# Eight of the second attention's sixteen probability blocks in one fp32 product, with new orders of work

### What does this kernel compute?

```python
x = L0_attn_x                                    # 4 x 512 x 256, fp32
x = x + 0.5 * ffn(layernorm(x))                  # router over 32 experts, top 8, silu(g) * u, down
x = x + attn(layernorm(x))
x = x + 0.5 * ffn(layernorm(x))
...
def attn(x):                                     # 16 heads of 16, 4 key heads, rope
    scores = einsum('bhqd,bhkd->bhqk', q, k) / sqrt(16)
    p = softmax(where(causal, scores, min))
    return einsum('bhqk,bhkd->bhqd', p, v) @ Wproj
```

### Which lines change?

Eight of the sixteen blocks of the second attention, those of the key tiles C0 and O1, are named in a list IN_ONE. For them ScalarE writes the exponential once, in fp32; VectorE makes no remainder; and TensorE multiplies V, read as fp32, with the fp32 probabilities in one product. A wait is chosen by block, and the lists of steps of all four engines are laid anew, over the whole kernel. A semaphore for remainders on GpSimd is added and not used in these lists. At the start the first transposes stand behind thirteen warming products (fifteen before), ScalarE takes the first transposed tile before the second third of the first weights, and two warming products stand later.

```diff
@@ the start of PE_ORDER
-    ("warm", 11), ("warm", 12), ("warm", 13), ("warm", 14), ("turn", "1", 0), ("turn", "1", 1), ("warm", 15), ("warm", 16), ("part", 0), ("warm", 17),
-    ("logits", 0), ("part", 1), ("part up",), ("G", 0), ("U", 0), ("spread", 0), ("G", 1), ("U", 1), ("G", 2), ("D", 0), ("U", 2), ("G", 3), ("U", 3),
+    ("warm", 11), ("warm", 12), ("turn", "1", 0), ("warm", 13), ("warm", 14), ("turn", "1", 1), ("part", 0), ("logits", 0), ("part up",),
+    ("warm", 15), ("part", 1), ("warm", 16), ("G", 0), ("spread", 0), ("U", 0), ("warm", 17), ("G", 1), ("U", 1), ("G", 2), ("U", 2), ("D", 0),
...
@@ the remainders of the second attention in DVE_ORDER
-    ("s", 2, 10), ("up", 2), ("s", 2, 11), ("s", 2, 12), ("lo", 2, 0, 0), ("s", 2, 13), ("h lo", 1), ("lo", 2, 0, 1), ("s", 2, 14), ("lo", 2, 0, 2),
-    ("lo", 2, 0, 3), ("lo", 2, 1, 0), ("gated", 3), ("s", 2, 15), ("m", 2, 1), ("lo", 2, 1, 1), ("lo", 2, 1, 2), ("lo", 2, 1, 3), ("h lo", 2),
+    ("up", 2), ("s", 2, 11), ("s", 2, 12), ("gated", 3), ("lo", 2, 0, 1), ("s", 2, 13), ("lo", 2, 0, 3), ("s", 2, 14), ("lo", 2, 1, 1), ("h lo", 2),
+    ("s", 2, 15), ("m", 2, 1), ("lo", 2, 1, 3), ("up", 3), ("lo", 2, 2, 1), ("gated", 4), ("lo", 2, 2, 3), ("lo", 2, 3, 1), ("back", 2, 0),
...
 WHOLE = {s: n + 1 for n, s in enumerate([s for s in TURNS if s[1] in ("1", "2")])}
 BLOCKS = [s[1:] for s in PE_ORDER if s[0] == "st"]
+IN_ONE = [(2, 0, 0), (2, 0, 2), (2, 1, 0), (2, 1, 2), (2, 2, 0), (2, 2, 2), (2, 3, 0), (2, 3, 2)]
 
 
 ACC = {t: n for n, tiles in enumerate(PAIRS) for t in tiles}
@@ -305,7 +305,8 @@
         v_done, roped_done = sem("v_done"), sem("roped_done")
         ks_hi_done, ks_done, qs_hi_done, qs_done = sem("ks_hi_done"), sem("ks_done"), sem("qs_hi_done"), sem("qs_done")
         m_done, later_done = sem("m_done"), sem("later_done")
-        prob_done, av_done, gathered = sem("prob_done"), sem("av_done"), sem("gathered")
+        prob_done, prob_pool = sem("prob_done"), sem("prob_pool")
+        av_done, gathered = sem("av_done"), sem("gathered")
         stored = sem("stored")
 
         block = ctx.enter_context(nc.Block())
@@ -323,6 +324,13 @@
 
         def is_split(p):
             return (split_rest, NTH["pool lo", p]) if ("pool lo", p) in NTH else (split_lo, NTH["split lo", p])
+
+        def is_prob(block):
+            if block in IN_ONE:
+                return is_taken(("st", *block))
+            if ("lo", *block) in POOL_ORDER:
+                return prob_pool, NTH["lo", *block]
+            return prob_done, NTH["lo", *block]
 
         def rows_at(t):
 
@@ -480,6 +488,7 @@
                     chunk(g_ps[:, t * P:(t + 1) * P], 0, 0, slice(t * P, (t + 1) * P))
                 elif name == "part up":
                     pe.wait_ge(first_lo, 2)
+                    pe.wait_ge(xt_lo_done, max(WHOLE["turn", "1", t] for t in PAIRS[0]))
                     chunk(u_slots[0][:, 0:FT], 0, 1, slice(0, FT))
                 elif name in ("G", "U"):
                     m, = at
@@ -625,13 +634,16 @@
                         pe.wait_ge(added, max(NTH["add", 1, q] for q in range(TILES) if ACC[q] == ACC[t]))
                         if half:
                             pe.wait_ge(gathered, NTH["gather", t, 0])
-                    pe.wait_ge(prob_done, q + 1)
+                    pe.wait_ge(*is_prob(at))
 
                     dst = acc[ACC[t]][0:2 * VA, :]
                     v = V[:, k, half, VA * (g % 2):VA * (g % 2 + 2)]
-                    p_hi, _, p_lo = prob_of(at)
-                    nc.tensor.matmul(dst, v, p_hi, start=new, stop=False)
-                    nc.tensor.matmul(dst, v, p_lo, start=False, stop=done).then_inc(av_done, 1)
+                    p_hi, p, p_lo = prob_of(at)
+                    if at in IN_ONE:
+                        nc.tensor.matmul(dst, v.bitcast(F32), p, start=new, stop=done).then_inc(av_done, 1)
+                    else:
+                        nc.tensor.matmul(dst, v, p_hi, start=new, stop=False)
+                        nc.tensor.matmul(dst, v, p_lo, start=False, stop=done).then_inc(av_done, 1)
                 elif name == "back":
                     t, half = at
                     pe.wait_ge(gathered, NTH["gather", t, half])
@@ -755,8 +767,11 @@
                     src, _, free = bank_of(("st", *at))
                     bias = const[:, BIAS[t, k]:BIAS[t, k] + 1] if (t, k) in BIAS else 0.0
                     p_hi, p, _ = prob_of(at)
-                    nc.scalar.activation(p_hi, src[:], ACT.Exp, scale=SCALE, bias=bias)
-                    nc.scalar.activation(p, src[:], ACT.Exp, scale=SCALE, bias=bias).then_inc(free, 1)
+                    if at in IN_ONE:
+                        nc.scalar.activation(p, src[:], ACT.Exp, scale=SCALE, bias=bias).then_inc(free, 1)
+                    else:
+                        nc.scalar.activation(p_hi, src[:], ACT.Exp, scale=SCALE, bias=bias)
+                        nc.scalar.activation(p, src[:], ACT.Exp, scale=SCALE, bias=bias).then_inc(free, 1)
 
             act.dma_start(X[:, O0, :], x[O0]).then_inc(x_in[O0], 16)
             act.dma_start(const[:, K_ID:K_COS], consts[:, K_ID:K_COS]).then_inc(ident_in, 16)
@@ -991,6 +1006,10 @@
                     p, = at
                     pool.wait_ge(split_hi, NTH["split hi", p])
                     tt(w_lo[:, p, :], w_in[:, p, :], w_hi[:, p, :].bitcast(F32), ALU.subtract).then_inc(split_rest, 1)
+                elif name == "lo":
+                    pool.wait_ge(*is_taken(("st", *at)))
+                    p_hi, p, p_lo = prob_of(at)
+                    tt(p_lo, p, p_hi.bitcast(F32), ALU.subtract).then_inc(prob_pool, 1)
                 elif name == "gate it":
                     m, = at
                     if m == NB_P:
```

More of the change, by code:

```diff
@@ L79 @@
     ("warm", 0), ("warm", 1), ("warm", 2), ("warm", 3), ("warm", 4), ("warm", 5), ("warm", 6), ("warm", 7), ("warm", 8), ("warm", 9), ("warm", 10),
-    ("warm", 11), ("warm", 12), ("warm", 13), ("warm", 14), ("turn", "1", 0), ("turn", "1", 1), ("warm", 15), ("warm", 16), ("part", 0), ("warm", 17),
[12 rows of a table removed]
-    ("begin gate", 1), ("gate", 1), ("up", 0), ("turn", "a", 2), ("turn", "a", 3), ("qkv", 2), ("begin up", 1), ("hidden", 0), ("up", 1), ("qkv", 3),
[9 rows of a table removed]
-    ("proj", 2), ("begin up", 5), ("hidden", 4), ("begin down", 3), ("down", 3), ("turn", "2", 2), ("up", 5), ("begin gate", 6), ("logit", "2", 2),
@@ new lines @@
+    ("begin up", 0), ("up", 0), ("gate", 1), ("turn", "a", 2), ("turn", "a", 3), ("qkv", 2), ("begin up", 1), ("hidden", 0), ("qkv", 3),
[8 rows of a table added]
+    ("av", 2, 3, 2), ("av", 2, 3, 3), ("begin gate", 5), ("back", 2, 1), ("gate", 5), ("begin up", 4), ("turn", "y", 2), ("up", 4), ("proj", 2),
+    ("down", 2), ("begin up", 5), ("up", 5), ("begin down", 3), ("turn", "2", 2), ("hidden", 4), ("down", 3), ("begin gate", 6), ("logit", "2", 2),
+    ("gate", 6), ("begin up", 6), ("up", 6), ("hidden", 5), ("begin down", 4), ("begin gate", 7), ("gate", 7), ("down", 4), ("begin down", 5),
@@ L108 @@
+    ("down", 5), ("begin gate", 8), ("hidden", 6), ("gate", 8), ("begin up", 7), ("up", 7), ("begin gate", 9), ("begin up", 8), ("hidden", 7),
+    ("gate", 9), ("up", 8), ("begin down", 6), ("down", 6), ("begin up", 9), ("hidden", 8), ("up", 9), ("begin gate", 10), ("gate", 10),
+    ("begin down", 7), ("down", 7), ("hidden", 9), ("begin gate", 11), ("begin up", 10), ("up", 10), ("begin down", 8), ("gate", 11), ("down", 8),
     ("hidden", 10), ("begin up", 11), ("up", 11), ("begin down", 9), ("down", 9), ("hidden", 11), ("begin down", 10), ("down", 10),
@@ L112 @@
 ACT_ORDER = [
-    ("first hi", 0), ("first hi", 1), ("turn", "1", 0), ("whole", "1", 0), ("first hi", 2), ("turn", "1", 1), ("whole", "1", 1), ("split hi", 1),
-    ("split hi", 2), ("tops", 0), ("split hi", 3), ("tanh", 0), ("split hi", 4), ("split hi", 5), ("spread", 0), ("tanh", 1), ("hi it", 0),
[6 rows of a table removed]
-    ("qkv", 0), ("ksplit", 0), ("hi it", 13), ("qkv", 1), ("kt", 0), ("ksplit", 1), ("qsplit", 1, 0), ("tanh", 15), ("qsplit", 1, 1), ("hi it", 14),
[4 rows of a table removed]
-    ("gate", 0), ("top", "2", 1), ("gate", 1), ("turn", "a", 2), ("turn", "a", 3), ("qkv", 2), ("ksplit", 2), ("hidden", 0), ("qkv", 3),
[4 rows of a table removed]
-    ("turn", "2", 2), ("whole", "2", 2), ("gate", 6), ("top", "2", 2), ("hidden", 5), ("gate", 7), ("hidden", 6), ("gate", 8), ("hidden", 7),
+    ("first hi", 0), ("turn", "1", 0), ("whole", "1", 0), ("turn", "1", 1), ("first hi", 1), ("whole", "1", 1), ("split hi", 1), ("first hi", 2),
+    ("split hi", 2), ("tops", 0), ("split hi", 3), ("tanh", 0), ("spread", 0), ("split hi", 4), ("split hi", 5), ("tanh", 1), ("split hi", 6),
[6 rows of a table added]
+    ("qkv", 0), ("ksplit", 0), ("qkv", 1), ("hi it", 13), ("kt", 0), ("qsplit", 1, 0), ("ksplit", 1), ("qsplit", 1, 1), ("tanh", 15), ("hi it", 14),
[4 rows of a table added]
```

(11 more changed lines are left out.)

### What does the profiler show before the change?

How to read it: one execution, slowest core, us unless ns; L and a number is a source line. 1 busy time by engine, 2 the same in 40 slices (tenths; PEclk the granted TensorE clock), 3 DMA queues, 4 the chain that set the end, 5 groups by cost and what they waited for, 6 DMA issues and landing times.

```text
span 233.2 us, 4046 instructions; the slowest of 8 cores (230.2 to 233.2 us)
## 1 busy us (share of the span) xinstructions
PE 216.9 (93%) x1480; PEld 187.9 (81%) x1480; DVE 160.9 (69%) x382; ACT 109.1 (47%) x220; POOL 76.6 (33%) x66
## 2 busy tenths in 40 slices
PE   7859979999999999999999999779899988999995
PEld 2649868999999999998789998657467856888894
DVE  3397887757795786877486677779986866654361
ACT  3564739653232347265672142361788933312131
POOL 8354689798000622232020523311020203034220
PEclk9997999999999999999999999999999999999999
DMA  5999994000000000000001000000000000000000
GB/s 131 296 298 327 354 292 175 1 0 3 0 3 0 0 4 0 0 3 0 0 3 45 3 3 1 0 3 0 0 0 1 3 0 0 3 0 0 0 27 22
DMA packets 5492, 11.67 MB, mean 50 GB/s; under 512 B 736, under 2 KB 2144, under 8 KB 5472
## 3 DMA queue, kind: packets, MB, share of 16 engines
q1 hardware_dynamic: 5040, 11.14, 15.2%
q10 hardware_dynamic: 432, 0.26, 0.5%
HBM read 11.14 MB, written 0.26 MB: 49 GB/s over the span
## 4 chain that ended last, share of the span: by engine, by line
PE 73%; DVE 12%; ACT 6%; issue 4%; DVEq 3%; POOL 0%; ACTq 0%; POOLq 0%
PE acc L513 4%; PE acc L514 4%; PE acc L515 4%; PE g_ps L442 4%; PE g_ps L444 4%; PE g_ps L443 4%; PE bank L423 3%; PE acc L475 3%; PE acc L460 3%; PE acc L462 2%; PE acc L461 2%; PE g_ps L430 2%; PE bank L603 2%; PE bank L610 2%; PE acc L633 2%
## 5 line engine op out<-in xcount | busy, mean ns | idle before, releaser
L1008 POOL TENSOR_TENSOR hid<-hid,R 128x512 f32<-128x512 f32 x12 | 15.8, 1320 | 68.2 <-DVE hid L814 60.6
L993 POOL TENSOR_TENSOR w_lo<-w_in,w_hi 128x768 fp32r<-128x768 f32 x17 | 32.3, 1917 | 14.9 <-ACT w_hi L649 14.8
L442 PE MATMUL g_ps<-xt_hi,w_hi 128*128 128x256 f32 (+1 forms) x98 | 29.2, 298 | 4.3 <-DVE hid L789 2.5
L649 ACT ACTIVATE h_hi<-t_ps 128x512 fp32r<-128x512 f32 x24 | 14.3, 598 | 30.9 <-PE t_ps L423 20.8
L443 PE MATMUL g_ps<-xt_lo,w_hi 128*128 128x256 f32 (+1 forms) x98 | 27.9, 285 | 0.0
L444 PE MATMUL g_ps<-xt_hi,w_lo 128*128 128x256 f32 (+1 forms) x98 | 27.9, 285 | 0.0
L513 PE MATMUL acc<-w_hi,h_hi 128*128 128x256 f32 x96 | 27.5, 287 | 0.0
L514 PE MATMUL acc<-w_lo,h_hi 128*128 128x256 f32 x96 | 27.1, 282 | 0.0
L515 PE MATMUL acc<-w_hi,h_lo 128*128 128x256 f32 x96 | 27.0, 281 | 0.0
L1000 POOL TENSOR_TENSOR hid<-hid,spread 128x512 f32<-128x512 f32 x12 | 16.0, 1334 | 33.6 <-DVE hid L789 33.5
L667 ACT ACTIVATE hid<-g_ps 128x512 f32<-128x512 f32 x24 | 14.4, 599 | 23.7 <-PE g_ps L444 23.6
(11 more groups left out here) (164 smaller groups left out, 613.8 us busy)
## 6 DMA issues: line engine op xcount, KB each, us to landing
w_in<-in_w SPq DMA_DIRECT2D x23, 384.0 KB, 12.9
X<-in_x SPq DMA_DIRECT2D x3, 128.0 KB, 9.4
w_in<-in_w SPq DMA_DIRECT2D x3, 128.0 KB, 4.7
qkv_in<-in_qkv SPq DMA_DIRECT2D x1, 384.0 KB, 15.2
proj_in<-in_proj SPq DMA_DIRECT2D x1, 256.0 KB, 15.0
mask<-in_mask SPq DMA_DIRECT2D x1, 256.0 KB, 2.7
out_y<-X SPq DMA_DIRECT2D x2, 128.0 KB, 2.0
X<-in_x ACTq DMA_DIRECT2D x1, 128.0 KB, 2.9
```

What stands on the lines that cost most here:

```text
L442: nc.tensor.matmul(dst, hi, xt_hi[:, c, cols], start=(c == 0), stop=False)
L649: return nc.scalar.activation(dst, src, ACT.Copy)
L993: tt(w_lo[:, p, :], w_in[:, p, :], w_hi[:, p, :].bitcast(F32), ALU.subtract).then_inc(split_rest, 1)
```

### What were the times without the change?

| | |
|---|---|
| time, median of 3 | 234.59 us (234.22 to 234.6) |
| the profiled execution's own time | 235.0 us |
| its span, core 2 | 233.2 us |
| spans of the eight cores | 230.2 to 233.2 us |
| TensorE busy | 216.9 us (93%) |
| VectorE busy | 160.9 us (69%) |
| ScalarE busy | 109.1 us (47%) |
| GpSimd busy | 76.6 us (33%) |

### What was predicted before the run?

The prediction took TensorE, nearly full in the second attention, to set the pace there. It summed 234.6 + 3.7 (fp32 products) - 2.2 (recovered stops) - 0.8 (start) to 235.5 us, range 232.4 to 237.8 us.

### What happened to the run time?

The kernel now needs 1.0% less time.

The changed kernel takes 232.31 us (median of 4; 231.95 to 232.56) where the kernel before takes 234.59 us: a ratio of 0.9898, with a 95% interval of 0.9875 to 0.9921. In the profiled execution the cores span 229.2 to 230.8 us, before 230.2 to 233.2 us.

A forecast was written before the change was run, and what follows sets the result against it.

The forecast's parts named there:

- the term for the order: Start of the kernel: first transposes stand behind thirteen warming products instead of fifteen, a lead counted as 0.8 us saved.
- the balance of the eight blocks: Second attention: 3.7 us more on TensorE for the fp32 products, against 2.2 us recovered from its stops.
- The cost of the fp32 product: Second attention, TensorE: two passes at two cycles for a column, 0.93 us instead of 0.47 us a block, adding 3.7 us.
- What the relief gives back: Second attention: exponentials (4.9 us) and remainders (5.9 us) removed from ScalarE and VectorE recover 2.2 us of TensorE's stops.
- The named way to the other side: Second attention: fp32 product near the pitch of two fp32r products, ending at about 232.5 us; faster by over 0.2%: 0.36.
- Nothing for the clock: Gate products at 18.03 us, 0.42 us each at the lower clock: a denser start may shorten this stretch; counted as nothing.

### Why was the prediction wrong?

The forecast was 235.5 us, slower; measured were 232.3 us, 2.3 us faster than before. Its sum is also miscounted: 234.6 + 3.7 - 2.2 - 0.8 is 235.3 us.

**The main cause of the outcome is the new order of the first feed-forward layer, not the eight blocks.** With that order alone, and all sixteen blocks as before, the kernel took 0.9918 of the time before (0.9886 to 0.9949), 1.9 us less. With all the rest of the change and the old order there, it took 0.9997 (0.998 to 1.0013). On the slowest kind of core, one whose low-clock stretch falls at 16 to 20 us, TensorE's idle time from 24 to 54 us went from 2.6 to 0.7 us; over all cores it went from 2.3 to 2.6 us down to 0.7 to 1.2 us.

**Two steps failed, and each alone would have left the forecast too high.** One is the term for the order, 0.8 us where 1.9 us were measured. The other is the balance of the eight blocks, a loss of 3.7 - 2.2 = 1.5 us where all but the first layer's order came to nothing measurable.

**The term for the order: "I count 0.8 us for the start".** It was read off the first transposes, whose lead of 0.8 us is real (6.55 us for 7.38 us) and gone by the first full gate block, at 12.9 us in both. The order behind it, up to 54 us, has no term in the sum, and the first layer's order saved 1.9 us in all, by stops of 1.03, 0.48 and 0.50 us at 32 to 37 us, in which TensorE waited for VectorE, and on other cores one of about 1.35 us at 40 to 42 us. They stood in the trace before; the forecast counted TensorE's stops only in the second attention.

**The cost of the fp32 product was right in kind and a little high.** Forecast: two passes at two cycles for a column, 0.93 us for a block and 3.7 us in all. Measured: 0.86 us and 3.1 us.

**What the relief gives back was too low for the new order and too high for the old.** Forecast: 2.2 us of TensorE's stops. With the fp32 blocks under the old lists the second attention took 35.7 us instead of 34.2 us, so 1.6 of 3.1 us came back, and the kernel was slower, 1.0057 (1.0035 to 1.0079). With the new lists behind the first layer the kernel took 0.9997 of the time, so all 3.1 us came back, to within the interval. In the second attention itself, from its first score product to its last transposes, it is less: 33.6 us, and 35.0 us with the 1.4 us of feed-forward products that the new order moved out of it, against 34.2 + 3.1 us, so 2.3 us. The rest came back where the moved products went.

**The named way to the other side was the wrong one.** It let the fp32 product run at the pitch of two fp32r products; 0.86 us against 0.47 us shows that it doesn't. It named 232.5 us, though its own terms give 234.6 - 2.2 - 0.8 = 231.6 us; that the measured time lies near 232.5 us is luck.

**"Nothing for the clock" was right as a count and wrong as a view.** The low-clock stretch wasn't shortened. But the slowest core of every profiled execution is one whose lowest clock falls at 16 us or later, and so its stops count. Moving the one normalisation behind the remainder in the kernel before took 1.2 us off the median core (232.1 to 230.9 us) and nothing off the time (1.0015, 0.999 to 1.004), because the cores with the late low clock stop elsewhere, at 32 to 37 us. The first four blocks in the new order gave 1.0009, the blocks behind them 0.9982, both together 0.9918: the new start alone leaves a stop of 1.3 us at 42 to 43 us on every core, and the blocks behind it alone leave those at 32 to 37 us on the late ones. Which of the moved steps in the first four blocks does it was not isolated.

### What carries over to other kernels?

A change that lays orders anew has to be costed over the whole kernel: list the stops of the bounding engine in every stage, not only in the stage that gives the change its name. Where the time is that of the slowest of eight cores, read the stops on the slowest kind of core; a stop that is plain on the typical core may be worth nothing, and two fixes may pay only together. Before calling a stage shorter, check that it holds the same work. When an engine holds long on a step, see whether it waits for an input or the step itself is long. Work moved from side engines onto the bounding engine needs an order laid for it: the same eight blocks cost 0.6% under the old order and nothing measurable under the new one, and the new order with all sixteen remainders, put back in one set of places, cost 2.4%.

### What did the hardware show that was not expected?

One fp32 product of 512 columns appears as two matmuls and holds TensorE for 0.86 us, 3.7 times the 0.23 us of an fp32r product. Low clock comes at 12 to 16 us, at 16 to 20 us or never on cores that run one program in one execution, and on the slowest core of before the late one goes with 1.0 to 1.4 us more than the early one (233.2 us against 231.8 to 232.2 us). It came back in the middle of a dense stretch behind stops, but not always: with one stop of 2.06 us the granted clock from 24 to 54 us was 0.94 on two cores and 1.00 on a third, and it was 0.85 from 150 to 196 us where stops for the remainders made 5.9 us.

A normalisation of 128x256 on VectorE took 2.03 to 2.05 us on seven cores of the kernel before, where GpSimd began a subtraction of 128x768 within 0.1 us of it, and 0.41 us on the eighth, where GpSimd stood idle as it began. With that step put back ahead of the remainder in the changed kernel, it took 2.09 or 2.10 us on three cores and 0.41 us on five of one execution, and TensorE's stop behind it was 2.06 us on the three and 0.35 to 0.37 us on the five. What decides between the two was not isolated.
